# A node projection's float32 product split in high and low parts, and the order of PE's work in a group

## The chip, the cores and the metric

The kernel runs on one core of a Trainium2 chip. Its engines are TensorE (PE; the loading of its stationary operand is shown as PEld), VectorE (DVE), ScalarE (ACT), GpSimd (POOL) and SyncE (SP). The metric is the device time of one execution in microseconds, as the median of several runs.

## The reference, cut to what matters

Two graph layers over 50000 nodes and 50000 edges, each followed by a residual and a layer norm. The part that counts here is the head of the first layer, a graph attention with 4 heads of 64:

```python
x_proj = (x @ lin_W.T).reshape(n, HEADS, OUT_DIM)       # x: 50000 x 256, lin_W: 256 x 256
s_src = jnp.einsum('nhd,hd->nh', x_proj, att_src)
s_dst = jnp.einsum('nhd,hd->nh', x_proj, att_dst)
att = s_src[src] + s_dst[dst] + edge_term               # leaky relu, softmax over edges of a dst
```

All is float32. The kernel sorts the edges by `dst` itself; for that it counts how often each key occurs.

## The kernel before, in words

The work is a chain of stages with a barrier between them: weights; projection and histogram; ranks of the edges; attention; normalisation and first products of the second layer; the edge network; last layer norm. Each stage has one program for each engine; they meet by semaphores only, and each engine takes its instructions strictly in the written order. So the order in a program, and what it waits for, sets the order of the work. `groups(eng, body)` runs a body over 98 groups of `G` = 4 tiles of 128 rows: four groups written out, then a loop of two groups a turn, then two written out. Buffers come in two sets, `s` = 0 and 1, by turns.

The change touches the weights stage and the stage of projection and histogram (lines 313 to 480).

Weights: PE transposes `lin_W` (L301) and multiplies it with the attention vectors (L305), so that `wst` holds 256 columns of the projection and 8 more which give `s_src` and `s_dst` at once, 264 (`XW`) in all; DVE copies it from PSUM (L286, L289). Other weights are already split there into a high part (a copy to the short float32 type `f32r`, L277) and a low part (the full value minus the high one, L275), two tensors each. Weight loads count on the semaphore `w_att`, except nine small bias loads on SP's queue, which count on `w_load` and for which only SP waits (L236).

Projection, for each group: SP loads four tiles of `x` (L141) as soon as PE has transposed the group two before; PE transposes them to PSUM (L377, banks `XB`, 128x512 for each half `k` of the 256 inputs); ACT copies them to `xT` (L461); PE multiplies (L394, banks `OB`, one for each tile), DVE adds the bias into `xps` (L438), and POOL stores `xps` to `XP` in HBM (L477). `xT` and `xps` have two sets of buffers; `XB` and `OB` have one. A float32 product is two instructions on PE.

Histogram, in the same groups: DVE makes two one-hot matrices of the low and high digit of each of 128 keys (`one_hots`, L327 and L328, 16 bit), PE multiplies them (L385) and sums up in one bank over all groups.

In a group PE takes: four histogram products of group g, eight transposes of g + 1, the projection of g. DVE takes, for each tile j of group g: the two one-hots of tile j of g + 1, then the addition of tile j of g (after PE's product, semaphore `pr_psum`). At the start of its body it waits until the store of group g - 2 has landed (`xp_stored`), and until the histogram of g - 1 is done (`h_acc`).

In a later stage (normalisation, lines 1020 to 1245) another projection is already written with high and low parts: ACT copies the high part (L1228), DVE subtracts (L1141), and PE takes three products for each half (L1190); likewise in the edge network (L1389 and L1429).

Of the kernel before, what the change touches and what calls it, by code (L numbers as in the profile page):

```python
# [21 lines left out]
P = 128  # L22
G = 4
# [33 lines left out]
def gnn_kernel(nc, x, src, dst, e128, e32, lin_W, att_src, att_dst, lin_edge_W, att_edge, bias,  # L57
# [90 lines left out]
    with top:  # L148
# [3 lines left out]
        def sem(name):  # L152
            return top.enter_context(nc.semaphore(name))
# [15 lines left out]
        iota = alloc(top, "iota", [P, max(NT, P)], f16)  # L169
        wst = alloc(top, "wst", [P, 2, XW])  # L170
        wedge = alloc(top, "wedge", [P, 4 * HEADS])
# [16 lines left out]
        with ph:  # L188
# [8 lines left out]
            ioi = alloc(ph, "ioi", [P, max(NT, P)], i32)  # L197
            s_zero, s_load, s_const = sem("w_zero"), sem("w_load"), sem("w_const")
            s_attl, s_mm, s_ev = sem("w_att"), sem("w_mm"), sem("w_ev")
            with nc.Block() as block:  # L200
# [19 lines left out]
                @block.sync  # L220
                def _(sp):
                    sp.wait_ge(s_zero, 1)
                    with nc.allow_non_contiguous_dma(reason="small weight vectors"):
                        for k, a in enumerate((att_src, att_dst, att_edge)):
                            for h in range(HEADS):
                                r = (h % 2) * HD
                                sp.dma_start(ab[r:r + HD, h // 2, k * HEADS + h:k * HEADS + h + 1],
                                             a[h, :].rearrange("(d a) -> d a", a=1)).then_inc(s_attl, 16)
                        for r, k, a, n in [(0, k, a, n) for k, (a, n) in enumerate(M0[:3])] + \
                                          [(r, 3, A0, R0) for r in STACK]:  # L230
                            sp.dma_start(b0s[r:r + n, k:k + 1], b0[a:a + n].rearrange("(d a) -> d a", a=1))\
                                .then_inc(s_load, 16)
                        for k, (a, n) in enumerate(M1):
                            sp.dma_start(b1s[0:n, k:k + 1], b1[a:a + n].rearrange("(d a) -> d a", a=1))\
                                .then_inc(s_load, 16)
                    sp.wait_ge(s_load, 16 * 9)  # L236

                @block.scalar
                def _(act):
# [15 lines left out]
                    act.dma_start(wgs[:], Wg).then_inc(s_attl, 16)  # L255
                    act.wait_ge(s_attl, 16 * (3 * HEADS + 18))

                @block.vector
                def _(dve):
# [6 lines left out]
                    c.did(nc.vector.memset(wedge[:], 0.0))  # L266
                    dve.wait_ge(s_attl, 16 * (3 * HEADS + 18))
                    parts = [(w0r, w0s, P, slice(0, 4)), (wgr, wgs, P, None)]
# [15 lines left out]
                    dve.wait_ge(s_mm, 1)  # L284
                    for k in range(2):
                        c.did(nc.vector.tensor_copy(wst[:, k, 0:D], B[k][:, 0:D]))  # L286
                    dve.wait_ge(s_mm, 2)
                    for k in range(2):
                        c.did(nc.vector.tensor_copy(wst[:, k, D:XW], B[2 + k][:, 0:8]))  # L289
                    c.wait()  # L290
# [5 lines left out]
                def _(pe):  # L296
                    pe.wait_ge(s_const, 8)
                    pe.wait_ge(s_attl, 16 * (3 * HEADS + 18))
                    for k in range(2):
# [15 lines left out]
        with srt:  # L315
# [18 lines left out]
            with ph:  # L334
                xin = [alloc(ph, f"xin{s}", [P, G, D]) for s in range(2)]
                xT = [alloc(ph, f"xT{s}", [P, 2, G * P]) for s in range(2)]
                xps = [alloc(ph, f"xps{s}", [P, G, XW]) for s in range(2)]
# [6 lines left out]
                x_loaded, xp_stored = sems("p_x_loaded"), sems("p_xp_stored")  # L344
                xt_psum, xt_a = sem("p_xt_psum"), sem("p_xt_act")
                pr_psum, pr_d = sem("p_pr_psum"), sem("p_pr_dve")
# [6 lines left out]
                with nc.Block() as block:  # L353
# [17 lines left out]
                    def _(pe):  # L371
                        def transposes(g, s, i, last):
                            pe.wait_ge(x_loaded[s], 16 * (i + 1) + 16 * last)
                            for k in range(2):
                                need(pe, xt_a, 2 * (g - 1) + k + 1)
                                for j in range(G):
                                    t = nc.tensor.transpose(XB[k][:, j * P:(j + 1) * P],  # L377
                                                            xin[s][:, j, k * P:(k + 1) * P], ident[:])
                                t.then_inc(xt_psum, 1)

                        def body(g, s, i, last):
                            pe.wait_ge(h_oh, g + 1)
                            for j in range(G):
# [3 lines left out]
                            t.then_inc(h_acc, 1)  # L387
                            if not late(g, 1):
                                transposes(g + 1, 1 - s, i if s == 0 else i + 1, late(g, 2))
                            pe.wait_ge(xt_a, 2 * (g + 1))  # L390
                            for j in range(G):
                                need(pe, pr_d, 4 * (g - 1) + j + 1)
                                for k in range(2):
                                    t = nc.tensor.matmul(OB[j][:, 0:XW], xT[s][:, k, j * P:(j + 1) * P], wst[:, k, :],  # L394
                                                         start=(k == 0), stop=(k == 1))
                                t.then_inc(pr_psum, 1)
                        pe.wait_ge(h_rows, 2)
# [11 lines left out]
                    def _(dve):  # L409
# [13 lines left out]
                        for q in range(2):  # L423
                            c.did(nc.vector.tensor_copy(LO[q][:], ki[q][:]))
                            c.did(nc.vector.tensor_copy(HI[q][:], ki[2 + q][:]))
                        c.wait()
                        for j in range(G):
                            one_hots(0, 0, j, h_oh, (0,))

                        def body(g, s, i, last):  # L430
                            need(dve, xp_stored[s], 16 * i)
                            if not late(g, 1):
                                need(dve, h_acc, g)
                            for j in range(G):
                                if not late(g, 1):
                                    one_hots(g + 1, 1 - s, j, h_oh, (0,))
                                dve.wait_ge(pr_psum, 4 * g + j + 1)
                                nc.vector.tensor_tensor(xps[s][:, j, :], OB[j][:, 0:XW], biasx[:], ALU.add).then_inc(pr_d, 1)  # L438
                        groups(dve, body)
                        dve.wait_ge(h_acc, GROUPS)  # L440
# [15 lines left out]
                    def _(act):  # L456
                        def both(g, s):
                            need(act, pr_psum, 4 * (g - 1))
                            for k in range(2):
                                act.wait_ge(xt_psum, 2 * g + k + 1)  # L460
                                nc.scalar.copy(xT[s][:, k, :], XB[k][:]).then_inc(xt_a, 1)  # L461

# [1322 lines left out]
```

## Time and profile before

| | |
|---|---|
| median of 3 runs | 5362.77 us (5358.97 to 5369.7) |
| profiled execution | 5367.09 us, span 5365.4 us, mean granted clock 0.904 |
| PE / PEld busy | 4301.6 us (80%) / 3424.4 us (64%) |
| DVE busy | 3840.8 us (72%) |
| ACT busy | 2765.8 us (52%) |
| POOL busy | 3311.7 us (62%) |
| projection L394, PE | 365.7 us busy, 1568 instructions |
| additions L438, DVE | 169.6 us busy, 392 instructions |
| store of `xps` | 98 of 528 KB, on POOL's queue |
| load of `xin` | 97 of 512 KB and a split last one, on SP's queue |

Shares are of the span. Busy times of one engine can't be added to those of another, as they run beside each other; how long a stage takes is read from its own stretch of the trace. The stage of projection and histogram reaches from about 37 to 567 us.

### The profile page before, as it was taken

To read this page: it belongs to the slowest core of one execution; us is meant where nothing else is said; L and a number is where in the kernel's file an instruction comes from. 1 tells how busy PE (TensorE), PEld (TensorE's weight loads), DVE (VectorE), ACT (ScalarE), POOL (GpSimd) and SP (SyncE) were. 2 spreads that over 40 slices of the span, in tenths; PEclk is the share of its full clock that TensorE was granted. 3 is DMA by queue.
4 is the path that set the end of the run, shared out by engine and by line. 5 is a ranking of instruction groups with operands and counts; after the bars stand their busy time and mean duration, and the time that the engine had idled before them with its cause. 6 is when DMAs were issued, how large, how long until landed. Compare 5 with 4: busy or idle time off the path is not lost. (4 is left out here: it accounts for less than half of the span.)

```text
span 5365.4 us, 99097 instructions
## 1 busy us (share of the span) xinstructions
PE 4301.6 (80%) x23300; PEld 3424.4 (64%) x23300; DVE 3840.8 (72%) x12974; ACT 2765.8 (52%) x6177; POOL 3311.7 (62%) x3119
## 2 busy tenths in 40 slices
PE   7999777777757776799999998999999989999300
PEld 5777433333324454699999986877877877878300
DVE  5666777777767776898989876666666666666564
ACT  1222233333324443466666656777777767777475
POOL 1111577777777775555555536777777787777432
PEclk9999888888878887899999998999999999999755
DMA  5666100000018775899999995666666666666496
GB/s 157 201 202 199 47 9 9 9 9 9 9 20 217 210 209 166 288 369 354 368 358 367 357 315 143 152 149 147 152 148 152 149 147 151 149 149 151 132 400 275
DMA packets 735369, 966.02 MB, mean 180 GB/s; under 512 B 180881, under 2 KB 634552, under 8 KB 722816
## 3 DMA queue, kind: packets, MB, share of 16 engines
q0 software_dynamic: 183840, 376.00, 30.6%
q10 hardware_dynamic: 216893, 321.19, 16.6%
q1 hardware_dynamic: 334583, 268.27, 15.5%
q8 instruction: 16, 0.26, 0.0%
q14 instruction: 37, 0.30, 0.0%
HBM read 540.38 MB, written 425.15 MB: 180 GB/s over the span
## 5 line engine op out<-in xcount | busy, mean ns | idle before, releaser
L1190 PE MATMUL bank<-w0r,n_x1T 128*128 128x406 f32 x4704 | 903.5, 351 | 32.4 <-ACT n_pa L1238 30.0
L1190 PEld LDWEIGHTS bank<-w0r,n_x1T 128*128 128x128 f32 x4704 | 868.5, 189 | 55.9 <-ACT n_pa L1238 53.7
L1337 POOL DMA_INDIRECT out_x<-u_sums,u_row x392 | 650.4, 1659 | 142.7 <-issue 105.7
L1389 PE MATMUL bank<-u_h,w1r 128*108 128x512 f32 (+1 forms) x2646 | 702.6, 411 | 0.0
L1066 POOL DMA_INDIRECT n_cg<-CT,n_last x392 | 449.3, 1146 | 176.6 <-issue 95.2
L1389 PEld LDWEIGHTS bank<-u_h,w1r 128*108 128x108 f32 (+1 forms) x2646 | 451.5, 177 | 133.3
L576 PE MATMUL bank<-table,ohloT 128*128 128x392 f32 x784 | 435.9, 645 | 82.5 <-DVE rank L621 82.0
L1319 POOL DMA_INDIRECT u_pa<-PA,u_rows x392 | 385.1, 982 | 169.4 <-issue 112.7
L1389 PE MATMUL bank<-w2r,u_h 108*128 108x256 f32 x3528 | 479.5, 280 | 0.0
L520 POOL DMA_INDIRECT DS<-by_dst,rank_int x392 | 387.8, 989 | 121.4 <-issue 101.8
L681 POOL DMA_INDIRECT xg<-XP,m_src x392 | 383.4, 978 | 128.4 <-issue 110.0
L528 POOL DMA_INDIRECT r_sgather<-XP,r_dst x392 | 381.7, 974 | 126.4 <-issue 119.2
L1319 POOL DMA_INDIRECT u_pb<-PB,u_rows x392 | 385.7, 984 | 119.5 <-issue 119.5
L1389 PEld LDWEIGHTS bank<-w2r,u_h 108*128 108x128 f32 x3528 | 443.6, 188 | 0.1
L328 DVE TENSOR_SCALAR ohhi<-iota,key_hi 128x392 f16<-128x392 f16 x1176 | 403.1, 343 | 0.0
L1377 PE MATMUL bank<-ident,u_pb 128*128 128x128 f32 (+1 forms) x1568 | 244.2, 279 | 151.8 <-DVE u_pb L1553 141.4
L394 PE MATMUL bank<-wst,xT 128*128 128x264 f32 x1568 | 365.7, 387 | 0.0
L477 POOL DMA_DIRECT2D XP<-xps x98 | 74.2, 757 | 462.6 <-DVE xps L438 446.6
L1482 ACT ACTIVATE u_h<-bank,b1s 108x512 fp32r<-108x512 f32 (+1 forms) x294 | 202.3, 688 | 246.2 <-PE bank L1403 246.2
L1377 PEld LDWEIGHTS bank<-ident,u_pb 128*128 128x128 f32 (+1 forms) x1568 | 187.9, 138 | 221.0 <-DVE u_pb L1553 153.1
L1553 DVE TENSOR_TENSOR u_pb<-u_pb,u_pa 128x512 f32<-128x512 f32 x294 | 194.6, 689 | 186.1 <-DMA u_pb<-PB,u_rows 185.7
L461 ACT COPY xT<-bank 128x512 f32<-128x512 f32 x196 | 105.5, 589 | 422.0 <-PE bank L377 422.0
(261 smaller groups left out, 10287.2 us busy)
## 6 DMA issues: line engine op xcount, KB each, us to landing
PA<-n_pa ACTq DMA_DIRECT2D x98, 816.0 KB, 6.1
PB<-n_pb ACTq DMA_DIRECT2D x98, 812.0 KB, 8.9
XP<-xps POOLq DMA_DIRECT2D x98, 528.0 KB, 4.1
CT<-ct ACTq DMA_DIRECT2D x98, 528.0 KB
n_xp<-XP SPq DMA_DIRECT2D x98, 528.0 KB
xin<-in_x SPq DMA_DIRECT2D x97, 512.0 KB, 4.8
n_x<-in_x SPq DMA_DIRECT2D x97, 512.0 KB, 9.8
out_x<-n_x ACTq DMA_DIRECT2D x97, 512.0 KB, 4.9
```

The costliest lines, as they stand in the source:

```text
L328: o = nc.vector.tensor_scalar(ohhi[q][s][:, j, :], iota[:, 0:NT], HI[q][:, t], None, ALU.is_equal)
L394: t = nc.tensor.matmul(OB[j][:, 0:XW], xT[s][:, k, j * P:(j + 1) * P], wst[:, k, :], start=(k == 0), stop=(k == 1))
L520: pool.indirect_dma_start(out=DS, out_offset=bass.IndirectOffsetOnAxis(ap=ri[s][:, j:j + 1], axis=0), in_=pd[s][:, j, :], in_offset=None). ...
L528: pool.indirect_dma_start(out=sg[s][:, j, :], out_offset=None, in_=XP, element_offset=D + HEADS, in_offset=bass.IndirectOffsetOnAxis(ap=ix ...
L576: nc.tensor.matmul(B[ub[b]][:, 0:NT], oT[b][:], tab[b][:], start=True, stop=True)\
L681: pool.indirect_dma_start(out=xg[r][:, j, :], out_offset=None, in_=XP, in_offset=bass.IndirectOffsetOnAxis(ap=sr[r][:, j:j + 1], axis=0))\
L1066: pool.indirect_dma_start(out=cg[s][:, j, :], out_offset=None, in_=CT, in_offset=bass.IndirectOffsetOnAxis(ap=il[s][:, j:j + 1], axis=0)). ...
L1190: o = nc.tensor.matmul(acc, xT[s][p][:, k, e], w0r[q][:, 2 * half + k, :], start=(n == 0), stop=(n == len(terms) - 1))
L1319: pool.indirect_dma_start(out=buf[s][:, j, 0:w], out_offset=None, in_=table, in_offset=bass.IndirectOffsetOnAxis(ap=ix[s][:, 1 - q, j:j + ...
L1337: pool.indirect_dma_start(out=out, out_offset=bass.IndirectOffsetOnAxis(ap=si[s][:, j:j + 1], axis=0), in_=yo[s][:, j, :], in_offset=None, ...
L1377: o = nc.tensor.transpose(TB[k % 2][0:n, j * P:(j + 1) * P], pb[s][:, j, a:a + n], ident[:])
L1389: o = nc.tensor.matmul(acc, a[p], b[q], start=(start and n == 0), stop=(stop and n == 2))
```

## The change

`wst` becomes two short-float32 tensors, a high and a low part; DVE makes the low one by four subtractions in the weights stage. `xT` becomes a high and a low tensor in each of its two sets: ACT's copy now writes the high part (its type rounds), and DVE subtracts it from PSUM into the low part (`low`, 128x512, twice a group), counted by the new semaphore `xt_d`. The projection of a tile takes, for each half `k`, high x high, high x low and low x high: six products that accumulate in one bank, where two float32 products stood. PE now waits for `xt_d` where it waited for ACT's `xt_a`. In PE's order of a group the histogram products come last. In DVE's order a `low` of the next group follows the additions of tiles 0 and 1, and the wait for the histogram (`h_acc`) stands right before the first one-hot. The bias loads of SP's queue count on `w_att` too, and all that wait for that semaphore wait for nine more loads.

```diff
--- before.py
+++ after.py
@@ -167,7 +167,7 @@
         upto = alloc(top, "upto", [P, P])
         after = alloc(top, "after", [P, P])
         iota = alloc(top, "iota", [P, max(NT, P)], f16)
-        wst = alloc(top, "wst", [P, 2, XW])
+        wst = [alloc(top, f"wst{q}", [P, 2, XW], f32r) for q in range(2)]
         wedge = alloc(top, "wedge", [P, 4 * HEADS])
         biasx = alloc(top, "biasx", [P, XW])
 
@@ -195,7 +195,7 @@
             le4 = alloc(ph, "le4", [P, 2, 4, KE])
             ab = alloc(ph, "ab", [P, 2, 3 * HEADS])
             ioi = alloc(ph, "ioi", [P, max(NT, P)], i32)
-            s_zero, s_load, s_const = sem("w_zero"), sem("w_load"), sem("w_const")
+            s_zero, s_const = sem("w_zero"), sem("w_const")
             s_attl, s_mm, s_ev = sem("w_att"), sem("w_mm"), sem("w_ev")
             with nc.Block() as block:
                 @block.gpsimd
@@ -229,11 +229,11 @@
                         for r, k, a, n in [(0, k, a, n) for k, (a, n) in enumerate(M0[:3])] + \
                                           [(r, 3, A0, R0) for r in STACK]:
                             sp.dma_start(b0s[r:r + n, k:k + 1], b0[a:a + n].rearrange("(d a) -> d a", a=1))\
-                                .then_inc(s_load, 16)
+                                .then_inc(s_attl, 16)
                         for k, (a, n) in enumerate(M1):
                             sp.dma_start(b1s[0:n, k:k + 1], b1[a:a + n].rearrange("(d a) -> d a", a=1))\
-                                .then_inc(s_load, 16)
-                    sp.wait_ge(s_load, 16 * 9)
+                                .then_inc(s_attl, 16)
+                    sp.wait_ge(s_attl, 16 * (3 * HEADS + 27))
 
                 @block.scalar
                 def _(act):
@@ -253,7 +253,7 @@
                     a, n = M1[-1]
                     act.dma_start(w2s[n:n + 1, 2, :], b2.rearrange("(a d) -> a d", a=1)).then_inc(s_attl, 16)
                     act.dma_start(wgs[:], Wg).then_inc(s_attl, 16)
-                    act.wait_ge(s_attl, 16 * (3 * HEADS + 18))
+                    act.wait_ge(s_attl, 16 * (3 * HEADS + 27))
 
                 @block.vector
                 def _(dve):
@@ -264,7 +264,7 @@
                     c.did(nc.vector.memset(biasx[:, D:XW], 0.0))
                     c.did(nc.vector.memset(KI[:, :, NT:NT + G], 0))
                     c.did(nc.vector.memset(wedge[:], 0.0))
-                    dve.wait_ge(s_attl, 16 * (3 * HEADS + 18))
+                    dve.wait_ge(s_attl, 16 * (3 * HEADS + 27))
                     parts = [(w0r, w0s, P, slice(0, 4)), (wgr, wgs, P, None)]
                     parts += [(w1r, w1s, n, k) for k, (a, n) in enumerate(M0[:3])]
                     parts += [(w2r, w2s, n + (k == 2), k) for k, (a, n) in enumerate(M1)]
@@ -282,11 +282,14 @@
                             c.did(nc.vector.tensor_copy(w1t[:], w1ts[:]))
                         c.wait()
                     dve.wait_ge(s_mm, 1)
-                    for k in range(2):
-                        c.did(nc.vector.tensor_copy(wst[:, k, 0:D], B[k][:, 0:D]))
                     dve.wait_ge(s_mm, 2)
-                    for k in range(2):
-                        c.did(nc.vector.tensor_copy(wst[:, k, D:XW], B[2 + k][:, 0:8]))
+                    halves = [(k, B[q + k][:, 0:n], slice(a, a + n)) for q, a, n in ((0, 0, D), (2, D, 2 * HEADS))
+                              for k in range(2)]
+                    for k, full, w in halves:
+                        c.did(nc.vector.tensor_copy(wst[0][:, k, w], full))
+                    c.wait()
+                    for k, full, w in halves:
+                        c.did(nc.vector.tensor_tensor(wst[1][:, k, w], full, wst[0][:, k, w].bitcast(f32), ALU.subtract))
                     c.wait()
                     for r in range(4):
                         c.did(nc.vector.tensor_copy(wedge[r * KE:(r + 1) * KE, r * HEADS:(r + 1) * HEADS],
@@ -295,7 +298,7 @@
                 @block.tensor
                 def _(pe):
                     pe.wait_ge(s_const, 8)
-                    pe.wait_ge(s_attl, 16 * (3 * HEADS + 18))
+                    pe.wait_ge(s_attl, 16 * (3 * HEADS + 27))
                     for k in range(2):
                         for c in range(2):
                             t = nc.tensor.transpose(B[k][:, c * P:(c + 1) * P], lw[:, c, k * P:(k + 1) * P], ident[:])
@@ -333,7 +336,7 @@
             ph = ExitStack()
             with ph:
                 xin = [alloc(ph, f"xin{s}", [P, G, D]) for s in range(2)]
-                xT = [alloc(ph, f"xT{s}", [P, 2, G * P]) for s in range(2)]
+                xT = [[alloc(ph, f"xT{s}{q}", [P, 2, G * P], f32r) for q in range(2)] for s in range(2)]
                 xps = [alloc(ph, f"xps{s}", [P, G, XW]) for s in range(2)]
                 kr = [alloc(ph, f"key_rows{q}", [P, NC, P], i32) for q in range(2)]
                 krf = [alloc(ph, f"key_rowsf{q}", [P, NC, P]) for q in range(2)]
@@ -342,7 +345,7 @@
                 tot = [alloc(ph, f"tot{q}", [P, NT]) for q in range(2)]
                 cum = alloc(ph, "cum", [P, NT])
                 x_loaded, xp_stored = sems("p_x_loaded"), sems("p_xp_stored")
-                xt_psum, xt_a = sem("p_xt_psum"), sem("p_xt_act")
+                xt_psum, xt_a, xt_d = sem("p_xt_psum"), sem("p_xt_act"), sem("p_xt_low")
                 pr_psum, pr_d = sem("p_pr_psum"), sem("p_pr_dve")
                 h_pad, h_loaded, h_rows, h_psum = sem("h_pad"), sem("h_loaded"), sem("h_rows"), sem("h_psum")
                 h_chain, h_oh, h_acc, h_hist, h_sums = sem("h_chain"), sem("h_oh"), sem("h_acc"), sem("h_hist"), sem("h_sums")
@@ -372,28 +375,28 @@
                         def transposes(g, s, i, last):
                             pe.wait_ge(x_loaded[s], 16 * (i + 1) + 16 * last)
                             for k in range(2):
-                                need(pe, xt_a, 2 * (g - 1) + k + 1)
+                                need(pe, xt_d, 2 * (g - 1) + k + 1)
                                 for j in range(G):
                                     t = nc.tensor.transpose(XB[k][:, j * P:(j + 1) * P],
                                                             xin[s][:, j, k * P:(k + 1) * P], ident[:])
                                 t.then_inc(xt_psum, 1)
 
                         def body(g, s, i, last):
+                            if not late(g, 1):
+                                transposes(g + 1, 1 - s, i if s == 0 else i + 1, late(g, 2))
+                            pe.wait_ge(xt_d, 2 * (g + 1))
+                            for j in range(G):
+                                need(pe, pr_d, 4 * (g - 1) + j + 1)
+                                for n, (k, p, q) in enumerate((k, p, q) for k in range(2) for p, q in ((0, 0), (0, 1), (1, 0))):
+                                    t = nc.tensor.matmul(OB[j][:, 0:XW], xT[s][p][:, k, j * P:(j + 1) * P], wst[q][:, k, :],
+                                                         start=(n == 0), stop=(n == 5))
+                                t.then_inc(pr_psum, 1)
                             pe.wait_ge(h_oh, g + 1)
                             for j in range(G):
                                 first = isinstance(g, int) and g == 0 and j == 0
                                 t = nc.tensor.matmul(HB[:, 0:NT], ohlo[0][s][:, j, :], ohhi[0][s][:, j, :],
                                                      start=first, stop=last and j == G - 1)
                             t.then_inc(h_acc, 1)
-                            if not late(g, 1):
-                                transposes(g + 1, 1 - s, i if s == 0 else i + 1, late(g, 2))
-                            pe.wait_ge(xt_a, 2 * (g + 1))
-                            for j in range(G):
-                                need(pe, pr_d, 4 * (g - 1) + j + 1)
-                                for k in range(2):
-                                    t = nc.tensor.matmul(OB[j][:, 0:XW], xT[s][:, k, j * P:(j + 1) * P], wst[:, k, :],
-                                                         start=(k == 0), stop=(k == 1))
-                                t.then_inc(pr_psum, 1)
                         pe.wait_ge(h_rows, 2)
                         for q in range(2):
                             for c in range(NC):
@@ -424,18 +427,27 @@
                             c.did(nc.vector.tensor_copy(LO[q][:], ki[q][:]))
                             c.did(nc.vector.tensor_copy(HI[q][:], ki[2 + q][:]))
                         c.wait()
+                        def low(g, s, k):
+                            dve.wait_ge(xt_a, 2 * g + k + 1)
+                            nc.vector.tensor_tensor(xT[s][1][:, k, :], XB[k][:], xT[s][0][:, k, :].bitcast(f32),
+                                                    ALU.subtract).then_inc(xt_d, 1)
+
                         for j in range(G):
                             one_hots(0, 0, j, h_oh, (0,))
+                        for k in range(2):
+                            low(0, 0, k)
 
                         def body(g, s, i, last):
                             need(dve, xp_stored[s], 16 * i)
-                            if not late(g, 1):
-                                need(dve, h_acc, g)
                             for j in range(G):
                                 if not late(g, 1):
+                                    if j == 0:
+                                        need(dve, h_acc, g)
                                     one_hots(g + 1, 1 - s, j, h_oh, (0,))
                                 dve.wait_ge(pr_psum, 4 * g + j + 1)
                                 nc.vector.tensor_tensor(xps[s][:, j, :], OB[j][:, 0:XW], biasx[:], ALU.add).then_inc(pr_d, 1)
+                                if j < 2 and not late(g, 1):
+                                    low(g + 1, 1 - s, j)
                         groups(dve, body)
                         dve.wait_ge(h_acc, GROUPS)
                         nc.vector.tensor_copy(hist[:], HB[:, 0:NT]).then_inc(h_hist, 1)
@@ -458,7 +470,7 @@
                             need(act, pr_psum, 4 * (g - 1))
                             for k in range(2):
                                 act.wait_ge(xt_psum, 2 * g + k + 1)
-                                nc.scalar.copy(xT[s][:, k, :], XB[k][:]).then_inc(xt_a, 1)
+                                nc.scalar.copy(xT[s][0][:, k, :], XB[k][:]).then_inc(xt_a, 1)
 
                         def body(g, s, i, last):
                             if not late(g, 1):
```

## Rows read from the trace of the kernel before

**Rows 1.** Busy time by engine, 300 to 400 us (PE, PEld, DVE, ACT, POOL; clock; DMA).

```profile
300.00:400.00 100.00, 99.42 (x531) 78.67 (x530) 63.01 (x227) 20.41 (x38) 14.33 (x19) 1.00 0.68 201
```

**Rows 2.** Timeline of a group: start, us, engine, line, operation, count [idle before <- releaser].

```profile
302.15 0.75 POOL L477 DMA_DIRECT2D XP<-xps  x1 [4.55 <-DVE xps L438]
...
302.86 10.98 SPq L141 DMA_DIRECT2D xin<-in_x  x3
...
306.27 0.84 PE L385 MATMUL bank<-ohhi,ohlo 128*128 128x392 f16 x4
306.27 0.43 DVE L438 TENSOR_TENSOR xps<-bank,biasx 128x264 f32<-128x264 f32 x1
306.62 0.25 DVE L327 TENSOR_SCALAR ohlo<-iota,key_lo 128x128 f16<-128x128 f16 x1
...
306.94 1.04 PE L377 MATMUL bank<-ident,xin 128*128 128x128 f32 x8
307.46 0.75 POOL L477 DMA_DIRECT2D XP<-xps  x1 [4.55 <-DVE xps L438]
...
307.81 3.73 PE L394 MATMUL bank<-wst,xT 128*128 128x264 f32 x16
308.91 0.43 DVE L438 TENSOR_TENSOR xps<-bank,biasx 128x264 f32<-128x264 f32 x1 [1.81 <-PE bank L394]
...
311.19 0.32 DVE L328 TENSOR_SCALAR ohhi<-iota,key_hi 128x392 f16<-128x392 f16 x1
...
311.57 0.84 PE L385 MATMUL bank<-ohhi,ohlo 128*128 128x392 f16 x4
```

**Rows 3.** Waits of 60 to 560 us: us in total, times, longest.

```profile
PEld bank L385 <- DVE ohhi L328: 41.6, 94, 0.4
...
DVE ohlo L327 <- DMA XP<-xps: 5.1, 3, 1.7
```

**Rows 4.** Short-float32 products of later stages: one line, timeline, one stretch.

```profile
L1190 PE MATMUL bank<-w0r,n_x1T x4704: 342/348/688, 2187.6 to 3209.7; 128*128 128x406 f32 x196
...
2649.69 7.21 PE L1190 MATMUL bank<-w0r,n_x1T 128*128 128x406 f32 x38
...
4014.41 1.23 PE L1389 MATMUL bank<-w2r,u_h 108*128 108x256 f32 x9
4015.47 0.52 PE L1389 MATMUL bank<-wgr,u_eT 128*128 128x256 f32 x3
...
2600.00:2700.00 100.00, 88.35 (x463) 84.89 (x462) 1.00 1.06 368
```

**Rows 5.** Timeline: one-hots at the stage's start, and a later stage's subtractions.

```profile
43.04 0.25 DVE L327 TENSOR_SCALAR ohlo<-iota,key_lo 128x128 f16<-128x128 f16 x1
...
43.44 0.25 DVE L327 TENSOR_SCALAR ohlo<-iota,key_lo 128x128 f16<-128x128 f16 x1
...
2651.93 1.28 DVE L1141 TENSOR_TENSOR n_x1T<-bank,n_x1T 128x512 fp32r<-128x512 f32 x2
```

**Rows 6.** Stores of `xps`, issue to landing.

```profile
DMA to landing us min/median/max: 3.4/4.1/5.3
```

**Rows 7.** Loads of `xin`, issue to landing.

```profile
DMA to landing us min/median/max: 3.3/4.8/5.0
```

**Rows 8.** Timeline of POOL at the end of the stage.

```profile
561.89 0.75 POOL L477 DMA_DIRECT2D XP<-xps  x1 [4.43 <-DVE xps L438]
```

**Rows 9.** Timeline of the weights stage and of the first group.

```profile
12.62 1.19 SPq L234 DMA_DIRECT2D b1s<-in_L_gnn_b  x3
19.57 1.01 DVE L277 CAST w0r<-w0s 128x1624 fp32r<-128x1624 f32 x1 [18.07 <-DMA wgs<-in_L_gnn_Wg]
...
27.31 0.76 DVE L286 COPY wst<-bank 128x256 f32<-128x256 f32 x2
...
29.25 1.28 ACT L461 ACT_TABLE_LOAD   x1 [29.25 <-PEq L200]
...
47.35 4.32 PE L394 MATMUL bank<-wst,xT 128*128 128x264 f32 x16
```

## The prediction

> **What bounds the kernel now.** I read the page first: PE is busy 80% of the span, DVE 72%, POOL 62%, and the page's chain of waits covers only the last stage, so the answer must come from the stage that the change touches. The row of the windows for this stage [rows 1] shows PE busy 99.4 of 100 us at a granted clock of 1.00 (its upper level, 2.4 GHz), DVE 63, ACT 20, POOL 14, the DMA engines 0.68. The stage repeats one group of four tiles 98 times, so the timeline of one group is the next view [rows 2]. From one start of the histogram products (306.27) to the next (311.57) a group takes 5.30 us. PE spends it so: histogram to transposes 0.67, transposes to projection 0.87, projection to the next histogram 3.76. The 16 passes of the projection share the 3.76, 0.235 each at most, but not all of it is work: the last one-hot ends on DVE at 311.19 + 0.32 = 311.51, and the histogram starts at 311.57. The view of waits shows it for the whole stage: the histogram's weight load stood idle 41.6 us in 94 times, 0.4 at most, for that one-hot [rows 3]. So PE's work is the bound, plus a short stall a group for that one-hot, which stands in DVE's order behind an addition that itself waits for the projection of tile 2. DVE is not full: the first addition waits 1.81 us for PE [rows 2].
>
> **PE after the change.** Histogram and transposes keep 0.67 + 0.87 = 1.54. The projection becomes 4 tiles x 2 halves x 3 products = 24 products of 128x264 where 16 passes stood. Before, no row has a short-float32 product of 264 columns. The nearest are in later stages: 128x406, 38 in 7.21 with a last one of 0.348, pitch 6.86/37 = 0.1855; and 108x256, nine from 4014.41 until the next kind starts at 4015.47, 1.06/9 = 0.118 [rows 4]. By columns these give 264 x 0.1855/406 = 0.1206 and 264 x 0.118/256 = 0.1217. The 406 row ran in a stretch granted 1.00 and has the same six-term accumulation, one PSUM bank after another, as the new loop. I take 0.121: 24 x 0.121 = 2.90. Upper end: the nine's whole 1.23 with the drain of the last, 0.137 each, 3.29 in all. Lower end: the 16-bit histogram products, four of 392 columns in 0.67 [rows 2], so 264 x 0.1675/392 = 0.113, 2.71 in all. The stall goes, because the one-hots of a group are now finished a whole projection before PE comes to its histogram. Sum for PE: 1.54 + 2.90 = 4.44, between 4.25 and 4.83.
>
> By the Trainium skill, TensorE: Matmul & The Clock Gate, "Wait — 56ns, not 53.3ns?", warm matmuls start N/2.4 GHz plus some 2.5 ns apart; from it I estimate 112.5 ns for 264 columns, which is the lower end again. The 406 row disagrees (0.1855 measured, an estimated 0.172 by that rule).
>
> **DVE after the change.** Without a wait for PE, pitches are: a pair of one-hots 0.40 (43.04 to 43.44, at the start of the stage, where nothing holds them) [rows 5]; addition to one-hot 0.35, start 306.27 to 306.62, with two waits between them that were already satisfied [rows 2]. Four tiles: 4 x 0.75 = 3.00. New are two subtractions of 128x512 from PSUM. The later stage has this very operation, two in 1.28 [rows 5]; less the 0.08 by which an operation overlaps the next (0.43 - 0.35) they add 1.20, 0.60 each, and one alone lasts 0.68. So 3.00 + 1.20 = 4.20 of work, 4.28 from the first one-hot's start to the end of the last addition (0.08 is the overlap of the last). Upper end: if no operation overlapped the next, 4 x (0.43 + 0.25 + 0.32) + 2 x 0.68 = 5.36. The row at 306.62 speaks against this end. DVE stays under PE, 4.20 against 4.44. ACT's copies are unchanged and far from full.
>
> **What is late next.** The new waits: PE's transposes of the next group and its projection wait for the subtractions, no longer for the copies. Those of a group stand in DVE's order about 2.7 us after that body's start; behind them DVE has 1.5 us of other work, then 0.40 of one-hots, before it needs PE's next first tile, for which PE needs 0.43 of transposes, 0.73 of products and about 0.2 of handover (308.91 is 1.10 after 307.81, four passes of which take some 0.9). So this loop does not close on the bound. The other loop does: DVE's body waits for the store of the group two before, as `xps` has two buffers. Today the last addition ends at 306.27 + 0.43 = 306.70, POOL issues at 307.46 (0.76 later), landing is 4.1 after the issue [rows 6]: 4.86 in all, inside a group of 5.30, and the waits show only 5.1 us in three places [rows 3]. With shorter groups it is seen: two groups must hold 0.76 + landing + 4.28. With a landing of 3.4 (the quickest) that is 4.22 a group, with 4.1 it is 4.57, with 4.8 4.92.
>
> Which landing? The store shares the DMA engines with the load of x, which takes 3.3 at its quickest and 4.8 as a rule [rows 7]. Now POOL's store is issued at 302.15 and SP's load at 302.86, 0.71 behind [rows 2]; a group later these are 307.46 and 308.17, the load 0.36 after the projection's start at 307.81. The load is second of two and pays. In the new order the first addition is ready about 0.87 + 0.73 + 0.2 = 1.8 after a histogram's end, and from there DVE needs 0.95 + 1.35 + 0.75 + 0.83 = 3.88 to the end of the last, so the store is issued at 1.8 + 3.88 + 0.76 = 6.44 and the next load at 4.44 + 0.87 + 0.36 = 5.67. The load then leads by some 0.8, more (to about 1.4) as soon as PE has time to spare, since PE is then held only by the subtractions. The store is second, but with a longer lead the load is mostly through. I take 4.0, close to the 4.1 of the row, with 3.4 and 4.8 as ends. The store's loop: (0.76 + 4.0 + 4.28)/2 = 4.52, just over PE's 4.44. **Forecast: 4.52 us a group.**
>
> A rule of the Trainium skill speaks against this: SBUF — State Buffer, "SBUF: two separate sides", says that VectorE's fast modes lock GpSimd out of a shared port, so that descriptors of a POOL-issued DMA wait. POOL's issue takes 0.75 beside one-hots (307.46) and 0.75 with none near (561.89) [rows 2, 8], so this trace shows no such delay; by the rule a store could wait for one large one-hot, 0.32, which I estimate at 0.16 us a group, 15 us in all.
>
> **Outside the steady groups.** Setup: four subtractions for the low weights; the copies of 128x256 there take 0.76 for two [rows 9], the 8-column ones a third of it, so about 1.0 us on DVE's chain. That all engines now also wait for the nine small bias loads: SP issues the last by 12.62 + 1.19 = 13.8, DVE starts at 19.57 after its last weight [rows 9], six microseconds later. I cost it at nothing; if one landed later, then still before the next stage began at 29.25 [rows 9], as SP waited for them in this one, so at most 29.25 - 19.57 = 9.7. First group: PE is slower there (its 16 passes took 4.32 against 3.73 later [rows 9]), and 24 products may lose more than 16 passes did, I take +1.0; the histogram no longer stands ahead of its transposes, so the subtractions there are about free. Tail: the last histogram now follows the last projection, 0.84 + 0.2 to its copy, against the 0.35 + 0.2 of an addition, +0.5. Sum +2.5 us. Later stages start behind a barrier and keep their times, so the gain passes through whole.
>
> **The sum.** 96 steady groups x (5.30 - 4.52) = 74.9, less 2.5, is 72.4. The profiled execution took 5367.1 us around a span of 5365.4; 5367.1 - 72.4 = 5294.7. That execution lies 4.3 above the median of the runs shown (5362.8), so the forecast is 5290.4.
>
> **The rivals.**
> *The store is second of two and pays in full:* landing 4.8 as for today's load, 4.92 a group, 96 x 0.38 - 2.5 = 34 saved, 5329. For it: the issue order does turn round, and the load's 4.8 against 3.3. Against: once the group exceeds 4.44, PE runs ahead and the load leads by more. With 17% it is the strongest.
> *PE's products are as cheap by columns as the histogram's, and the store is quick:* 1.54 + 2.71 = 4.25, store loop 4.22 to 4.28; 4.27 a group saves 96 x 1.03 - 2.5 = 96, 5266. Against: both short-float32 rows lie above 0.113. 9%.
> *DVE takes the whole gain:* no overlap between its operations, 5.36 a group, 96 x 0.06 + 2.5 = 8 more, 5371. For it: durations add up so; against: the satisfied waits at 306.62 cost nothing. 5%.
> *Slower: a product costs too much.* Place: the 24 products on PE. PE's group passes 5.30 when one costs (5.30 - 1.54)/24 = 0.157 or more. At today's 0.235 for a pass it would be 7.18, and 96 x 1.88 + 2.5 = 183 us more, 5546. This is also how the change would fail to do what it says: if the products ran in passes as now. Against: in the later stage 4704 instructions are 98 x 48, one for each product [rows 4]. 5%.
>
> **How the numbers follow.** Forecast 62%, its own range 5279 to 5307 (landing 3.6 to 4.3, products 0.113 to 0.125); the rivals 17, 9, 5 and 5%; 2% for what I have not thought of, shared. The range reaches to the first two rivals: 5266 to 5329. About 0.2%, 10.7 us, is what a measurement of this kernel can tell from no change. Faster by more 88%, slower by more 7%, within 5%.
>
> **What would show it.** Right: groups 4.4 to 4.6 us apart, products of 264 columns at a pitch of 0.121, no idle time of the histogram's weight load for a one-hot, subtractions of about 0.68, PE still over 95% busy, and DVE's first one-hot waiting now and then for the store. Wrong: a wait of each group for a store that lands after 4.5 or more; a pitch from 0.13 on; DVE over 95% busy; or a granted clock under 1.00 in this stage.

## The result and the profile after

The changed kernel takes 5282.1 us (median of 7 runs, 5278.5 to 5290.3) against 5362.5 of the kernel before (8 runs beside it): a ratio of 0.9853, with a 95% interval of 0.9841 to 0.9864. That is 80 us less; the forecast was 72.4 less, 5290.4. The profiled execution took 5293.5 us, 73.6 less than the one of before.

The first view is again the one by stretch of time. Both rows are of the kernel after; the columns are those of [rows 1] (PE, PEld, DVE, ACT, POOL; clock; DMA share, GB/s).

```profile
60.00:460.00 400.00, 399.16 (x3212) 373.24 (x3212) 376.32 (x1250) 96.14 (x178) 67.42 (x90) 1.00 0.69 237
300.00:400.00 100.00, 99.97 (x806) 93.42 (x805) 94.25 (x314) 24.17 (x45) 16.65 (x22) 1.00 0.69 240
```

PE is still full, at a granted clock of 1.00. DVE has gone from 63 to 94, and the traffic from 201 to 240 GB/s at nearly the same busy share of the DMA engines. The timeline of one group, kernel after, answers [rows 2]:

```profile
301.67 9.31 SPq L141 DMA_DIRECT2D xin<-in_x  x3
302.45 0.26 DVE L330 TENSOR_SCALAR ohlo<-iota,key_lo 128x128 f16<-128x128 f16 x1 [0.40 <-DMA XP<-xps]
...
302.80 0.75 POOL L489 DMA_DIRECT2D XP<-xps  x1 [3.59 <-DVE xps L448]
...
304.24 0.84 PE L397 MATMUL bank<-ohhi,ohlo 128*128 128x392 f16 x4
304.53 0.68 DVE L432 TENSOR_TENSOR xT<-bank,xT 128x512 fp32r<-128x512 f32 x1
...
304.92 1.04 PE L380 MATMUL bank<-ident,xin 128*128 128x128 f32 x8
...
305.68 2.97 PEld L391 LDWEIGHTS bank<-wst,xT 128*128 128x128 f32 x24
305.71 3.16 PE L391 MATMUL bank<-wst,xT 128*128 128x264 f32 x24
...
306.25 0.43 DVE L448 TENSOR_TENSOR xps<-bank,biasx 128x264 f32<-128x264 f32 x1
...
307.43 0.75 POOL L489 DMA_DIRECT2D XP<-xps  x1 [3.88 <-DVE xps L448]
...
308.71 0.84 PE L397 MATMUL bank<-ohhi,ohlo 128*128 128x392 f16 x4
```

From histogram to histogram a group now takes 308.71 - 304.24 = 4.47 us; it took 5.30. PE spends it as 0.68 (histogram to transposes), 0.79 (transposes to projection) and 3.00 (24 products, 0.125 each). No PE line carries a bracket, so PE waits for nobody. DVE's one-hot at 302.45 waited 0.40 for a store. The waits of the stretch from 60 to 460 us (total, times, longest) say how often:

```profile
DVE ohlo L330 <- DMA XP<-xps: 22.2, 60, 1.3
PEld bank L380 <- DVE xT L432: 1.8, 4, 0.8
```

The wait of the histogram's weight load for a one-hot, 41.6 us in [rows 3], is gone. A wait for the store has taken its place in 60 groups, but on DVE. PE waits only 1.8 us, for subtractions that stand behind it in DVE's order. Transfers of the same stretch, with the median from issue to landing, against 4.1 and 4.8 in [rows 6, 7]:

```profile
XP<-xps POOLq DMA_DIRECT2D x90, 528.0 KB, 3.8
xin<-in_x SPq DMA_DIRECT2D x89, 512.0 KB, 3.3
```

**The account by the trace.** 96 groups x (5.30 - 4.47) = 79.7 us. The next stage's first product on PE, before and after, closes the account:

```profile
572.61 1.64 PE L557 MATMUL bank<-start,ident 128*128 128x392 f32 x2 [4.80 <-PEq L353]
```

```profile
494.88 1.64 PE L569 MATMUL bank<-start,ident 128*128 128x392 f32 x2 [4.80 <-PEq L356]
```

It starts 77.7 earlier. Unrounded, a group goes from 5.304 to 4.467, which makes 80.3. Of the 2.6 in between, 2.0 lie in six groups that take 4.5 to 5.3 us (with four buffers for the store, experiment 3, no group does), and 0.6 at the two ends of the stage. The later stages of this one execution give back another 4; the medians, 80 apart, do not show that.

### The profile page after: what moved, and what is told of

Read it like the earlier page. It is cut to its first block and busy times, and to the rows that moved or that the text cites. A ratio compares the mean times of both kernels' runs of the same rounds, so it can differ in the third digit from the quotient of the medians.

```text
span 5291.8 us, 100957 instructions
## 1 busy us (share of the span) xinstructions
PE 4233.4 (80%) x24084; PEld 3436.3 (65%) x24084; DVE 3928.7 (74%) x13174; ACT 2764.0 (52%) x6177; POOL 3314.0 (63%) x3119
## 5 line engine op out<-in xcount | busy, mean ns | idle before, releaser
L330 DVE TENSOR_SCALAR ohlo<-iota,key_lo 128x128 f16<-128x128 f16 x1176 | 304.3, 259 | 25.8 <-DMA XP<-xps 23.0
L391 PE MATMUL bank<-wst,xT 128*128 128x264 f32 x2352 | 311.4, 288 | 0.0
```

The lines of the kernel that those rows point to most:

```text
L391: t = nc.tensor.matmul(OB[j][:, 0:XW], xT[s][p][:, k, j * P:(j + 1) * P], wst[q][:, k, :], start=(n == 0), stop=(n == 5))
```

## The experiments

Ratios are against runs of the kernel before on the same chip. First the change in two halves.

**1. The order alone.** In the kernel before, the histogram block moves behind the projection; float32 products stay.

```diff
 def body(g, s, i, last):
-    pe.wait_ge(h_oh, g + 1)
-    ...
-    t.then_inc(h_acc, 1)
     if not late(g, 1):
         transposes(...)
     ...
         t.then_inc(pr_psum, 1)
+    pe.wait_ge(h_oh, g + 1)
+    ...
+    t.then_inc(h_acc, 1)
```

> The kernel before with one edit: the histogram products stand last in PE's group; the products stay float32. Theory (PE's work is the bound, and the histogram's wait for the last one-hot lay on it): a group of 0.68 + 0.87 + 3.57 = about 5.12 us instead of 5.30, no wait of the histogram for a one-hot, 96 x 0.18 = 17 us faster than before, about 5345. Rival (the wait only moves, to the transposes or to the projection): 5.30 a group, no change.

Measured: 5341.1, ratio 0.9955 (0.9938 to 0.9971), 25 us less. PE's timeline:

```profile
304.73 0.83 PE L394 MATMUL bank<-ohhi,ohlo 128*128 128x392 f16 x4
305.39 1.04 PE L377 MATMUL bank<-ident,xin 128*128 128x128 f32 x8
306.26 3.73 PE L388 MATMUL bank<-wst,xT 128*128 128x264 f32 x16
309.83 0.83 PE L394 MATMUL bank<-ohhi,ohlo 128*128 128x392 f16 x4
```

The group takes 5.10 and no wait stands before the histogram: 96 x 0.20 = 19 us are the stall of [rows 3]: of the 0.4 a group that the weight load stood idle there, PE lost 0.20. The other 6 come from the start of the stage, where the projection no longer stands behind the histogram and its first one-hots: it starts at 40.86 instead of 47.35 [rows 9], of which some 0.65 come from an earlier setup in this execution:

```profile
40.86 3.97 PE L388 MATMUL bank<-wst,xT 128*128 128x264 f32 x16
```

**2. The split alone.** The kernel after, with PE's old order (the same block moved back).

> The changed kernel with PE's old order: the histogram products stand first in the group. Theory (the order is needed for the split): the histogram waits for the last one-hot, which now stands behind two subtractions and three additions on DVE; from the first tile's product DVE needs 0.2 + 3.45 us to get there, so a group is 0.68 + 0.79 + 0.75 + 3.65 = 5.87 us, 96 x 0.57 = 55 us slower than before, about 5417. Rival (DVE has run ahead, the order is worth no more than the old stall): 4.5 to 4.7 a group, 5282 to 5305.

Measured: 5439.2, ratio 1.0131 (1.0114 to 1.0148), 73 us **more** than before. PE, and DVE's lines between:

```profile
300.87 1.04 PE L380 MATMUL bank<-ident,xin 128*128 128x128 f32 x8
301.66 3.15 PE L397 MATMUL bank<-wst,xT 128*128 128x264 f32 x24
306.21 0.84 PE L388 MATMUL bank<-ohhi,ohlo 128*128 128x392 f16 x4 [1.40 <-DVE ohhi L331]
```

```profile
302.67 0.43 DVE L448 TENSOR_TENSOR xps<-bank,biasx 128x264 f32<-128x264 f32 x1 [1.80 <-PE bank L397]
303.02 0.68 DVE L432 TENSOR_TENSOR xT<-bank,xT 128x512 fp32r<-128x512 f32 x1
...
304.35 0.68 DVE L432 TENSOR_TENSOR xT<-bank,xT 128x512 fp32r<-128x512 f32 x1
...
305.84 0.32 DVE L331 TENSOR_SCALAR ohhi<-iota,key_hi 128x392 f16<-128x392 f16 x1
```

The products are as fast as in the full change, and PE waits. The last one-hot (305.84 + 0.32) stands on DVE behind three additions and the two new subtractions, the first addition waits for the projection, and the histogram at the head of the next group waits for that one-hot: 0.67 + 0.79 + 1.01 (to the first addition) + 3.49 (DVE) + 0.06 = 6.02 a group (5.87 were expected), all of it in series. The short stall of [rows 3] becomes 1.4 us. So the halves do not add: -25 and +73, together -80. The order takes DVE's chain out of PE's loop, and only then does the cheaper product count.

**3. Four buffers for the store.** The kernel after with four sets of `xps`, so that a store has four groups' time. Two semaphores of the stage are shared with others to make room.

```diff
-xps = [alloc(ph, f"xps{s}", [P, G, XW]) for s in range(2)]
+xps = [alloc(ph, f"xps{s}", [P, G, XW]) for s in range(RING)]
...
-        groups(dve, body)
+        rings(dve, body)
...
-        groups(pool, body)
+        rings(pool, body)
```

> The changed kernel with four sets of the buffer that is stored instead of two. Theory (PE's work alone sets the 4.47 us; DVE's waits for the store, 22 us in 60 places, are hidden): no wait for the store is left, 4.47 a group, the changed kernel's time within 3 us, about 5282. Rival (the store's loop and PE share the bound): 4.35 to 4.42 a group, 5 to 12 us below the changed kernel.

Measured: 5292.3, ratio 0.9859 (0.9843 to 0.9875), as the change itself. The wait for the store is gone from the list. The row of 300 to 400 us (columns as above) and PE's timeline:

```profile
300.00:400.00 100.00, 100.00 (x809) 93.85 (x808) 94.69 (x313) 23.77 (x45) 17.32 (x23) 1.00 0.68 236
```

```profile
302.21 0.84 PE L397 MATMUL bank<-ohhi,ohlo 128*128 128x392 f16 x4
302.88 1.04 PE L380 MATMUL bank<-ident,xin 128*128 128x128 f32 x8
303.67 3.16 PE L391 MATMUL bank<-wst,xT 128*128 128x264 f32 x24
306.67 0.84 PE L397 MATMUL bank<-ohhi,ohlo 128*128 128x392 f16 x4
```

The group stays at 4.46, so PE's own work sets the 4.47. Of DVE's 22 us of waiting all but some 2 were free: the six long groups are gone, and the next stage begins at 492.3 instead of 494.9.

**4. Two products instead of three.** The kernel after without high x times low weight. That term is missing from its sum; the time serves to test the bound.

```diff
-for p, q in ((0, 0), (0, 1), (1, 0))
+for p, q in ((0, 0), (1, 0))
```

> The changed kernel without the product of high x and low weights: 16 products in a group instead of 24, all else kept. PE's work falls to 4.47 - 8 x 0.125 = 3.47 us. Theory (three limits lie close together; the store's loop is next): (0.75 + 3.8 + 4.28)/2 = 4.42 a group, only some 5 us below the changed kernel, 5277; DVE waits for the store in nearly every group. Rival one (DVE is next and the store's loop gives way): 4.2 to 4.3, 16 to 25 us below, about 5262. Rival two (PE still sets the pace): 3.5, 93 us below, about 5190.

Measured: 5290.8, ratio 0.9857 (0.9841 to 0.9874): a third of the products less, and nothing gained. PE is busy 85 of 100 us. The timeline of two groups:

```profile
300.96 0.75 POOL L489 DMA_DIRECT2D XP<-xps  x1 [4.03 <-DVE xps L448]
...
304.98 0.26 DVE L330 TENSOR_SCALAR ohlo<-iota,key_lo 128x128 f16<-128x128 f16 x1 [0.62 <-DMA XP<-xps]
...
308.77 0.43 DVE L448 TENSOR_TENSOR xps<-bank,biasx 128x264 f32<-128x264 f32 x1
...
309.95 0.75 POOL L489 DMA_DIRECT2D XP<-xps  x1 [4.08 <-DVE xps L448]
...
313.98 0.25 DVE L330 TENSOR_SCALAR ohlo<-iota,key_lo 128x128 f16<-128x128 f16 x1 [0.64 <-DMA XP<-xps]
```

This is the prediction's store loop, closed: DVE's body 304.98 to 309.20 (4.22), POOL's issue 0.75 later, landing 4.03 after it at 313.98. Two groups hold 9.00, 4.50 each, against 4.52 in the prediction's formula; only every second body waits (the one at 309.12 does not). So the loop exists as written, and it lies level with PE's work of the full change: with either lifted the other stays.

**5. Both at once.** Experiments 3 and 4 together (the same term is missing).

> Both edits that changed nothing alone: the changed kernel without the product of high x and low weights (it leaves that term of the sum out), and four sets of the stored buffer. Theory (PE's work at 4.47 us and the store's loop at 4.48 were two limits one behind the other; with both gone DVE's own 4.2 us is next): 4.2 to 4.3 a group, 96 x 0.2 = 16 to 25 us below the changed kernel, a ratio of about 0.982 to the kernel before. Rival (transposes that wait for a subtraction, as they did with two products alone, hold the pace): 4.47 again, ratio 0.985.

Measured: 5255.5, ratio 0.9789 (0.9772 to 0.9805), about 34 us under the change by the ratios. The row of 300 to 400 us:

```profile
300.00:400.00 100.00, 90.23 (x681) 78.00 (x680) 100.00 (x341) 28.58 (x49) 18.11 (x24) 1.00 0.78 260
```

Now DVE is full, at 4.13 a group (histogram at 302.22 and at 306.35); 96 x 0.34 = 33 us, more than the 16 to 25 expected from DVE's work at 4.2 to 4.3. Three limits lie within 8%: PE 4.47, the store loop 4.4 to 4.5, DVE 4.13. Lifting the first or the second alone gives nothing, lifting both gives the distance to the third.

**6. Half as many columns to a product.** The kernel after with each product as two of 132 columns: the same sum, 48 products a group. What is the floor of a product?

```diff
+for w in (slice(0, XW // 2), slice(XW // 2, XW)):
     for n, (k, p, q) in ...:
-        matmul(OB[j][:, 0:XW], ..., wst[q][:, k, :], ...)
+        matmul(OB[j][:, w], ..., wst[q][:, k, w], ...)
```

 Rival one (the loading of 128 columns of weights sets a floor of 0.118 to 0.121): 48 x 0.12 = 5.8 us, a group of 7.2 us, about 265 us more, 5550. Rival two (columns alone): 3.0, no change.

Measured, one run: 5541.0, 6.86 a group; the expected price by columns, 4.8 a group, is refuted. PE and its weight load:

```profile
301.37 5.55 PE L392 MATMUL bank<-wst,xT 128*128 128x132 f32 x48
306.76 0.84 PE L398 MATMUL bank<-ohhi,ohlo 128*128 128x392 f16 x4
```

```profile
301.34 5.44 PEld L392 LDWEIGHTS bank<-wst,xT 128*128 128x128 f32 x48
```

5.39 us for 48 products are 0.112 each, though the columns have halved: half the columns save a tenth of the price. Under the columns lies a floor of 0.112, and 264 columns at 0.125 are only just above it. That each product loads its own 128 stationary columns is what both kinds share; that this load makes the floor is likely but not shown, as no run changed the number of stationary columns. By the Trainium skill, TensorE: Matmul & The Clock Gate, "LDWEIGHTS (loading the stationary operand)", a load lasts its columns over 1.2 GHz, an estimated 107 ns for 128; the run's 112 lies 5 above it.

**7. One product, no low parts.** High x times high weight only, four store buffers, no subtractions; the sum lacks all low parts. Where does the stage end if PE and DVE give way?

> The changed kernel with high x high alone and without DVE's subtractions of x, four stored buffers: the low parts are left out. PE's work is 1.47 + 8 x 0.125 = 2.5 us, DVE's 3.0 to 3.1. Theory (DVE is next, then the DMA engines with 0.69 x 4.47 = 3.1 us of work a group): 3.1 to 3.5 a group, 93 to 130 us below the changed kernel, about 5170. Rival (transfers in flight hold it at what two of them take one after the other, 3.8): 64 us below, 5220.

Measured, one run: 5174.2, some 3.2 to 3.3 a group. The row of 200 to 300 us, and a wait of 60 to 360:

```profile
200.00:300.00 100.00, 81.37 (x603) 65.29 (x602) 91.26 (x364) 32.26 (x60) 23.46 (x31) 1.00 0.98 326
```

```profile
PE bank L380 <- DMA xin<-in_x: 55.6, 68, 2.0
```

The DMA engines are at 0.98 and PE waits for `x`. Loads and stores are the fourth limit, some 0.9 us a group under DVE's 4.13; whether the full DMA engines or the two buffers of `xin` set it was not told apart.

**8. The first subtractions earlier.** The kernel after, with the first group's two subtractions ahead of the digits of the keys on DVE.

```diff
+        for k in range(2):
+            low(0, 0, k)
         c.wait()
         ...
         for j in range(G):
             one_hots(0, 0, j, h_oh, (0,))
-        for k in range(2):
-            low(0, 0, k)
```

> The changed kernel with the first group's two subtractions set before the key chain on DVE instead of behind the first one-hots; nothing else. Theory (the first projection waits for them, it starts at 47.7 us and with the order alone at 40.9): the first additions start about 2.5 us earlier, all later steps too, so 2 to 4 us below the changed kernel, ratio to the kernel before about 0.985. Rival (the key chain is the later one in this group): no change.

Measured: 5291.3, ratio 0.9856 (0.984 to 0.9873), which can't be told from the change. The trace shows the step where it should be, first in the kernel after, then in this one:

```profile
45.32 1.28 DVE L432 TENSOR_TENSOR xT<-bank,xT 128x512 fp32r<-128x512 f32 x2
...
49.45 0.43 DVE L448 TENSOR_TENSOR xps<-bank,biasx 128x264 f32<-128x264 f32 x1 [2.45 <-PE bank L391]
```

```profile
40.71 1.28 DVE L423 TENSOR_TENSOR xT<-bank,xT 128x512 fp32r<-128x512 f32 x2
...
46.31 0.43 DVE L448 TENSOR_TENSOR xps<-bank,biasx 128x264 f32<-128x264 f32 x1
```

The first addition comes 3.1 us earlier and the next stage 3.1 (491.7 for 494.8), of which some 0.4 come from an earlier setup. That is a real but small gain by the trace, below what the times can show.

## Why the prediction came out as it did, point by point

**What bounds a group: PE, not the store loop that the prediction named.** The prediction put the store loop (4.52) just over PE's work (4.44). Experiment 3 shows PE's work to be the bound: without any wait for the store the group stays at 4.46. Experiment 4 shows the loop at 4.50 once PE's work is out of its way. The two limits lie within 1% of each other, and the step that chose between them chose the wrong one. That forecast and measurement of the group differ by only 0.05 us is therefore in part luck: either limit gives nearly the same time. Had readers acted on it and given the store more buffers, they would have gained nothing that the times show. The measured 5282.1 lies 3 us above the lower end of the range, 5279. That end is a group of 4.40; the conditions named beside it (landing 3.6, products 0.113) give 4.32 and 5271 by the prediction's own formula.

**The mis-sized terms.** A product: 0.125 for 0.121, because the pitch was scaled from 406 columns in proportion. From the two measured points, (0.1855 - 0.125)/142 = 0.43 ns a column, which leaves some 0.012 us that columns do not explain, and experiment 6 shows a floor below. 24 x 0.004 = 0.10 more for the 24 products. Transposes to projection: 0.79 for 0.87, taken over from [rows 2]. With float32 products it is 0.87 (experiment 1), with short-float32 ones 0.79 (experiment 2), so it belongs to the kind of product that follows. The two errors nearly cancel: 4.47 for 4.44. By the Trainium skill, TensorE: Matmul & The Clock Gate, "Wait — 56ns, not 53.3ns?", the 264 columns would start an estimated 112.5 ns apart; the trace has 125, above the rule as the prediction's row of 406 columns was.

**Landing.** 3.8 for 4.0. The load is issued at 301.67 and the store at 302.80, 1.1 ahead, inside the 0.8 to 1.4 of the prediction. The strongest rival, a store that pays 4.8, did not come. The median landing of the load fell from 4.8 to 3.3, its quickest of [rows 7]. With 3.8 the loop is (0.75 + 3.8 + 4.23)/2 = 4.39; the store that released the one-hot at 302.45 was issued at 298.45 and took 4.00, with which it is 4.49. So the slower stores make the loop level with PE.

**DVE.** 4.23 from the first one-hot to the last addition's end (302.45 to 306.68), forecast 4.28; subtractions 0.68, as forecast. The rival in which DVE takes the whole gain needed operations that do not overlap; they overlap as in [rows 5]. Experiment 5 gives DVE's work alone as 4.13, forecast 4.20.

**A product costs too much.** It needed 0.157; it cost 0.125. But experiment 2 shows a way to slower that the rivals did not have: the same products in the old order lose 73 us. The prediction gave the order only "the stall goes", worth 96 x some 0.2; its larger worth, that the split would not have paid without it, was not seen.

**POOL's issue beside DVE.** The rule on the shared port (the Trainium skill, SBUF — State Buffer, "SBUF: two separate sides") would have let descriptors wait. POOL's issue takes 0.75 in a stage where DVE is now busy 94%, and follows the last addition by 0.75 (306.68 to 307.43), as before (0.76). No delay shows.

**The ends of the stage.** Sum +2.5 forecast, +0.6 measured; the six long groups cost another 2.0, which the sum did not have. Tail: from the last projection's end to the next stage 7.72 for 7.38 before, +0.3 for a forecast of +0.5; the last projection itself is 0.5 shorter, which the sum left out. Setup, kernel after, to set beside [rows 9]:

```profile
19.79 1.01 DVE L277 CAST w0r<-w0s 128x1624 fp32r<-128x1624 f32 x1 [18.29 <-DMA b1s<-in_L_gnn_b]
...
28.47 0.90 DVE L292 TENSOR_TENSOR wst<-bank,wst 128x256 fp32r<-128x256 f32 x4
...
30.40 1.28 ACT L473 ACT_TABLE_LOAD   x1 [30.40 <-PEq L200]
```

The next stage begins 1.15 later, for a forecast of 1.0; DVE's first work is now released by a bias load and starts 0.2 later, for a forecast of nothing. The first group is where the sum hid two opposite steps. "The subtractions there are about free" was wrong by itself: they stand behind the key chain and the first one-hots, and the first projection starts at 47.74 where the order alone would start it at 40.86 (experiment 1). The order's gain there, 6.5, was not in the sum either. Net, the first addition comes 0.4 later than before, although the setup made the whole stage 1.1 later: the first group had gained 0.7 by then. From the first projection to the second it then took 6.3 where it had taken 5.9, +0.4 for a forecast of +1.0.

**What stays open.** The profiled executions differ by 73.6 and the medians by 80.3; the interval of the ratio covers 73 to 85. Of the 4 us that the later stages returned in the profiled execution, the traces place about 3 in the normalisation and 1.7 in the edge network, whose code is unchanged; why is open.

## What to carry to other kernels

A product that is cheaper on one engine pays only after the chain of another engine is out of its loop: look at what stands between one product and the next in every engine's order, and move the independent work to the place where its inputs are a whole step old. Where two limits come out within a few per cent of each other, say so instead of choosing, and lift them together; here each alone was worth nothing and both 34 us. A price scaled by columns needs a second point, since there can be a floor that fewer columns do not lower, 0.112 us here.

## What the hardware showed that was not expected

The floor of a short-float32 product, 0.112 us at 132 columns against 0.125 at 264 (experiment 6). And transfers that land sooner under more traffic: the store went from 4.1 to 3.8 and the load from 4.8 to 3.3 while the stage went from 201 to 240 GB/s, with load and store now issued 1.1 us apart, load first, where before they were 0.7 apart, store first. The other runs go the same way. Where the store is issued first, by 0.5 to 0.9 (the kernel before, experiments 1, 2 and 6), the load lands after 4.6 to 4.9. Where the load is issued first, by 0.7 to 1.3 (the change, experiments 3, 4, 5 and 8), it lands after 3.3 to 3.6. Among the first four the traffic hardly matters: 4.9 at 155 GB/s in experiment 6, 4.8 at 201 before. At a busy share of 0.98 (experiment 7) the store took 5.7 and the load 4.9. So below that share the load's landing goes with the order of issue, but no run changed that order alone.
